# Three shared accumulators in the attention, and the weight sums on one engine

### Which function is being tuned?

```python
x = x + layernorm(attention(layernorm(x)))
x = x + layernorm(ffn(layernorm(x)))

# inside attention, for every head:
scores = einsum('bhqd,bhkd->bhqk', q, k) * scale
attn = softmax(scores, axis=-1)
out = einsum('bhqk,bhkd->bhqd', attn, v)

# inside ffn, for w1 (4096 x 1024) and w2 (1024 x 4096):
def weight_quant(w):
    scale = 1.0 / clip(mean(abs(w)), 1e-05)
    return clip(round(w * scale), -1, 1) / scale
```

### What does the change do?

It has two parts. In the attention, the three accumulators become one ring: chunk `qc` of a pair takes number `2*qc mod 3` for head A and `(2*qc+1) mod 3` for head B, in the order accA, accA2, accB. So the chunks of a pair take A0 B1, A2 B0, A1 B2, A0 B1, and the next pair begins with A0 B1 again. Each first matmul waits for the last copy out of the accumulator that it writes. The order of the copies stays. In the weight preparation, all eight sums are taken by VectorE, where every second one was ScalarE's.

```diff
@@ quant_weight
-                redv = [0] * max(2, nbatch)
+                redv = []
                 sv.wait(SY)
                 sv.wait(G)
-                ss.wait(SY)
-                ss.wait(G)
-                last_s = 0
                 for c in range(nbatch):
-                    sl = c % 2
-                    eng = SY if sl == 0 else G
                     if c >= 2:
-                        if sl == 0:
-                            sv.wait(eng, redv[c - 2])
-                        else:
-                            ss.wait(eng, redv[c - 2])
-                    lv = dstg[sl].inc(eng.dma_start(
...
+                        sv.wait(SY, redv[c - 2])
+                        sv.wait(G, redv[c - 2])
+                    eng = SY if c % 2 == 0 else G
+                    lv = dstg[c % 2].inc(eng.dma_start(
...
-                    if sl == 0:
-                        dstg[sl].wait(V, lv)
-                        redv[c] = sv.inc(V.tensor_reduce(
-                            nrm[:, c % 16:c % 16 + 1], stg[sl][:, 0:bw],
-                            axis=AX.X, op=OP.add, apply_absolute_value=True))
-                    else:
-                        dstg[sl].wait(S, lv)
-                        ss.wait(S)
-                        redv[c] = last_s = ss.inc(S.activation(
-                            qh16[:, 0:bw], stg[sl][:, 0:bw], AF.Abs,
-                            accum_out=nrm[:, c % 16:c % 16 + 1]))
+                    dstg[c % 2].wait(V, lv)
+                    redv.append(sv.inc(V.tensor_reduce(
+                        nrm[:, c % 16:c % 16 + 1], stg[c % 2][:, 0:bw],
+                        axis=AX.X, op=OP.add, apply_absolute_value=True)))
                 sv.wait(V)
-                ss.wait(V, last_s)
@@ attention
-                    epivA = [0, 0]
-                    epivB = 0
+                    accr = [accA, accA2, accB]
+                    epivN = [0, 0, 0]
...
-                        accAd = accA if qc % 2 == 0 else accA2
+                        accAd = accr[(2 * qc) % 3]
+                        accBd = accr[(2 * qc + 1) % 3]
                         if kt == 0:
-                            sv.wait(TE, epivA[qc % 2])
+                            sv.wait(TE, epivN[(2 * qc) % 3])
                         TE.matmul(accAd[:], dc4[:, kt, 0:65], ptil[pl][:, 0:512],
                                   start=(kt == 0), stop=(kt == NKT - 1))
                         if kt == 0:
-                            sv.wait(TE, epivB)
+                            sv.wait(TE, epivN[(2 * qc + 1) % 3])
                         avv3[pl] = st.inc(TE.matmul(
-                            accB[:], dc4[:, kt, 65:130], ptil[pl][:, 512:1024],
+                            accBd[:], dc4[:, kt, 65:130], ptil[pl][:, 512:1024],
                             start=(kt == 0), stop=(kt == NKT - 1)))
...
                             V.tensor_copy(lbufB[0:1, qc * 512:(qc + 1) * 512],
-                                          accB[64:65, :])
-                            epivB = sv.inc(V.tensor_copy(
+                                          accBd[64:65, :])
+                            epivN[(2 * qc + 1) % 3] = sv.inc(V.tensor_copy(
                                 tmpB[p % 2][:, qc * 512:(qc + 1) * 512],
-                                accB[0:64, :]))
+                                accBd[0:64, :]))
                             V.tensor_copy(lbufA[0:1, qc * 512:(qc + 1) * 512],
                                           accAd[64:65, :])
-                            epivA[qc % 2] = epiv = sv.inc(V.tensor_copy(
+                            epivN[(2 * qc) % 3] = epiv = sv.inc(V.tensor_copy(
                                 attA[0:64, p * T + qc * 512:p * T + (qc + 1) * 512],
                                 accAd[0:64, :]))
```

More of the change, by code:

```diff
@@ L255, in quant_weight @@
                 bw = nb * width
-                redv = [0] * max(2, nbatch)
+                redv = []
                 sv.wait(SY)
                 sv.wait(G)
-                ss.wait(SY)
-                ss.wait(G)
-                last_s = 0
                 for c in range(nbatch):
-                    sl = c % 2
-                    eng = SY if sl == 0 else G
                     if c >= 2:
-                        if sl == 0:
-                            sv.wait(eng, redv[c - 2])
-                        else:
-                            ss.wait(eng, redv[c - 2])
-                    lv = dstg[sl].inc(eng.dma_start(
-                        stg[sl][:, 0:bw].rearrange("p (c n) -> p c n", n=width),
+                        sv.wait(SY, redv[c - 2])
+                        sv.wait(G, redv[c - 2])
+                    eng = SY if c % 2 == 0 else G
+                    lv = dstg[c % 2].inc(eng.dma_start(
+                        stg[c % 2][:, 0:bw].rearrange("p (c n) -> p c n", n=width),
                         src_h[c * nb * 128:(c + 1) * nb * 128, :].rearrange(
                             "(c p) n -> p c n", p=128)), 16)
-                    if sl == 0:
-                        dstg[sl].wait(V, lv)
-                        redv[c] = sv.inc(V.tensor_reduce(
-                            nrm[:, c % 16:c % 16 + 1], stg[sl][:, 0:bw],
-                            axis=AX.X, op=OP.add, apply_absolute_value=True))
-                    else:
-                        dstg[sl].wait(S, lv)
-                        ss.wait(S)
-                        redv[c] = last_s = ss.inc(S.activation(
-                            qh16[:, 0:bw], stg[sl][:, 0:bw], AF.Abs,
-                            accum_out=nrm[:, c % 16:c % 16 + 1]))
+                    dstg[c % 2].wait(V, lv)
+                    redv.append(sv.inc(V.tensor_reduce(
+                        nrm[:, c % 16:c % 16 + 1], stg[c % 2][:, 0:bw],
+                        axis=AX.X, op=OP.add, apply_absolute_value=True)))
                 sv.wait(V)
-                ss.wait(V, last_s)
                 sv.inc(V.tensor_reduce(nrm[:, 20:21], nrm[:, 0:nbatch],
```

### Where does the old version spend its time?

How to read it: one execution, slowest core, us unless ns; L and a number is a source line. 1 busy time by engine, 2 the same in 40 slices (tenths; PEclk the granted TensorE clock), 3 DMA queues, 4 the chain that set the end, 5 groups by cost and what they waited for, 6 DMA issues and landing times. The chain is left out here.

```text
span 4678.4 us, 42229 instructions; the slowest of 8 cores (4650.8 to 4678.4 us)
## 1 busy us (share of the span) xinstructions
PE 2843.7 (61%) x12366; PEld 1057.6 (23%) x12366; DVE 2017.5 (43%) x3528; ACT 1876.2 (40%) x2171; POOL 51.7 (1%) x94
## 2 busy tenths in 40 slices
PE   0000487888882332878888842328886886376777
PEld 0000232222220111332222211113332332132333
DVE  1223343564645444343464644434443444334333
ACT  0223235878871221338887822212221221424232
POOL 0000000000000000000000000000000000100000
PEclk9999998999995665999998966659997997688888
DMA  7776110000001222000000002241111111432231
GB/s 202 260 273 220 57 34 1 3 3 5 3 5 45 68 70 86 28 14 1 5 3 5 3 23 68 68 135 46 46 52 56 47 50 43 156 104 94 99 117 68
DMA packets 154953, 311.69 MB, mean 67 GB/s; under 512 B 65445, under 2 KB 98277, under 8 KB 150630
## 3 DMA queue, kind: packets, MB, share of 16 engines
q1 hardware_dynamic: 139946, 235.54, 15.4%
q0 software_dynamic: 14784, 73.44, 4.7%
HBM read 206.16 MB, written 98.60 MB: 65 GB/s over the span
## 5 line engine op out<-in xcount | busy, mean ns | idle before, releaser
L715 ACT ACTIVATE ptil<-sc,negM 128x1024 bf16<-128x1024 f32 x1024 | 1044.2, 1150 | 209.3 <-PE sc L654 208.5
L728 PE MATMUL accB<-ptil,vres 128*65 128x512 bf16 x1024 | 399.2, 390 | 57.8 <-DVE tmpB L738 57.8
L651 PE MATMUL sc<-qres,kres 64*128 64x512 bf16 x1024 | 396.4, 388 | 52.6 <-ACT ptil L715 4.5
L724 PE MATMUL accA<-ptil,vres 128*65 128x512 bf16 x1024 | 426.0, 416 | 1.0 <-ACT ptil L715 0.8
L654 PE MATMUL sc<-qres,kres 64*128 64x512 bf16 x1024 | 407.6, 398 | 0.0
L1199 PE MATMUL p2a<-w2q,ring 128*128 128x512 bf16 x1024 | 239.1, 397 | 179.2 <-DVE outt L1216 154.0
L1025 ACT ACTIVATE hsb<-pcA,convb_s 128x512 bf16<-128x512 f32 x128 | 88.0, 687 | 525.5 <-PE pcA L1016 485.5
L888 PE MATMUL pw<-ident,xqtm 128*128 128x128 bf16 x256 | 32.4, 307 | 418.2 <-DVE xqtm L879 418.2
L992 PE MATMUL pwA<-xqd,w1q 128*128 128x512 bf16 x1024 | 245.1, 382 | 44.3 <-DVE hsc L1001 44.3
L159 ACT ACTIVATE stat<-stat 128x1 f32<-128x1 f32 x128 | 25.5, 199 | 576.3 <-DVE stat L154 576.3
L736 DVE COPY lbufB<-accB 1x512 f32<-1x512 f32 x64 | 43.8, 685 | 487.2 <-PE accB L728 472.8
(11 more groups left out here) (202 smaller groups left out, 4220.6 us busy)
## 6 DMA issues: line engine op xcount, KB each, us to landing
hs_sp<-hsb SPq DMA_DIRECT2D x64, 512.0 KB, 2.7
ring<-hs_sp SPq DMA_DIRECT2D x8, 4096.0 KB, 15.3
wstg<-w1t SPq DMA_DIRECT2D x8, 2048.0 KB, 11.5
wstg<-w1t POOLq DMA_DIRECT2D x8, 2048.0 KB, 13.7
wstg<-w2t SPq DMA_DIRECT2D x8, 2048.0 KB, 11.9
wstg<-w2t POOLq DMA_DIRECT2D x8, 2048.0 KB, 13.3
xra<-x SPq DMA_DIRECT2D x32, 512.0 KB, 3.6
xrb<-x SPq DMA_DIRECT2D x32, 512.0 KB, 4.4
```

What stands on the lines that cost most here:

```text
L651: TE.matmul(sc[sl][:, 0:512], kc_[0:64, kt * 128:(kt + 1) * 128], qc_[0:64, qc * 512:(qc + 1) * 512], start=True, stop=True, tile_position ...
L715: expv[pl] = ss.inc(S.activation(ptil[pl][:], sc[sl][:], AF.Exp, bias=negM[:, p:p + 1], scale=1.0))
L724: TE.matmul(accAd[:], dc4[:, kt, 0:65], ptil[pl][:, 0:512], start=(kt == 0), stop=(kt == NKT - 1))
L728: avv3[pl] = st.inc(TE.matmul(accB[:], dc4[:, kt, 65:130], ptil[pl][:, 512:1024], start=(kt == 0), stop=(kt == NKT - 1)))
```

### What were the times without the change?

| what | before |
|---|---|
| time, median of 3 runs | 4680.44 us (4676.54 to 4737.34) |
| profiled execution, time | 4679.96 us |
| profiled execution, span of the slowest core | 4678.4 us |
| PE busy / ACT busy / DVE busy | 2843.7 / 1876.2 / 2017.5 us |
| exponential (L715), 1024 times | busy 1044.2 us, idle before 209.3 us, 208.5 of it for the scores (L654) |
| first value matmul of head B (L728) | TensorE idle before it 57.8 us, released by the copy of L738 |
| first value matmul of head A (L724) | TensorE idle before it 1.0 us |

### What did the forecast say?

The prediction took ScalarE's exponentials to bound the attention, where the larger part acts. It summed 4680 + 88 + 3 + 5 = 4776 us, 8 times in 10 between 4755 and 4815 us, with 0.57 for slower by over 2%.

### Faster or slower?

The kernel now needs 4.4% more time.

| what | before | after |
|---|---|---|
| time, median | 4679.39 us (10 runs) | 4880.48 us (9 runs, 4866.88 to 4954.28) |
| ratio | | 1.0443, 95% interval 1.0416 to 1.0469 |
| span of the profiled core | 4678.4 us | 4878.3 us |
| mean granted TensorE clock of that core | 0.863 | 0.836 |
| first to last exponential, first sequence | 625.7 us | 724.6 us |

In some executions, whatever the kernel, the cores of one die get a lower clock and the time is longer, as in the 4954.28 us above, and the ratios leave those out.

What follows compares the result with a forecast made beforehand.

Steps and rivals of the forecast that it cites:

- the ring doesn't remove a wait but makes it longer: Attention chunk starts: each chunk begins after the fourth copy instead of the second, 1.42 us later.
- ScalarE can't make it up: Attention: ScalarE runs without a gap for the rest of each chunk, so the later starts cost 88 us over 2 x 31 boundaries.
- 88 + 3 us: Attention: 88 us from inner chunk boundaries, plus 3 us from head A's matmul also waiting at 14 boundaries between pairs.
- The rival by which half of it would be regained: Attention: TensorE's matmuls could outrun the exponentials, so only half of the 88 us appears, 4730 us; no separate chance given.
- The estimate of 0.2 us more at the boundaries between pairs: Attention: head A's matmul now stands behind the wait too, 0.2 us at each of 14 boundaries, 3 us in all.
- the sums: Weight preparation: VectorE's 4.42 us replace ScalarE's 3.62 us and blocks can queue, but both wait for DMA; 5 us for both weights.
- its far case: Attention boundaries: a longer wait lowers TensorE's clock, about 1 us more at each, 4840 us; no separate chance given.
- one gap among dense matmuls is shorter than what stood ahead of the row in which the clock had fallen: Attention boundaries: the reason given against the lower clock, seen at 0.62 with TensorE 0.36 us busy in 2 us.

### Why was the prediction wrong, and where it was right?

**The main cause, as measured.** With a shared ring of three accumulators every chunk of the attention starts after the fourth of VectorE's copies instead of the second. TensorE's wait at a chunk's start grows from 0.92 to 2.33 us. That costs 89 us over 62 boundaries. In or just after the longer wait TensorE's granted clock falls from 1.00 to 0.50, at 49 of the 62 boundaries of the slowest core, and this costs 111 us more. With the wait filled by eight useless matmuls the clock stayed at 1.00, and the two attention stages together took 1342.1 us, against 1452.7 us with the change and 1253.4 us before.

**Right: the ring doesn't remove a wait but makes it longer.** The prediction read from the order of the accumulators that each boundary waits for the last copy, 1.42 us later than before. The trace has 1.41 us (2.33 against 0.92) within a pair. Over all 62 boundaries TensorE's waits grew from 58.8 to 150.5 us. With the old accumulators but the copies swapped, so that head B is read out last, the kernel took 4881.98 us, as slow as with the ring. With the ring and the copies swapped, so that most boundaries wait only for the second copy, it took 4711.14 us.

**Right: ScalarE can't make it up.** 88 + 3 us were summed for the attention. With the clock held up by the extra matmuls the two stages were 88.7 us longer than before, and ScalarE's idle time at the 62 boundaries went from 40.0 to 130.9 us. The rival by which half of it would be regained, for 4730 us, is out. The estimate of 0.2 us more at the boundaries between pairs is seen as well: with the clock up ScalarE's idle there is 2.26 us instead of 2.04.

**Right in size, off the main path: the sums.** 5 us were taken for the sums of both weights on VectorE alone. With the whole change the first exponential came 5.4 us later, with the sums moved alone 2.9 us.

**Wrong: the clock was set aside.** The prediction named the fall of the clock as its far case, at 1 us for each boundary and 4840 us in all, and argued it away: one gap among dense matmuls is shorter than what stood ahead of the row in which the clock had fallen. That step failed. One gap of 2.33 us among dense matmuls (2.66 us between pairs) was enough at 49 of 62 boundaries, in the gap itself at 33 and up to 1.8 us after it at 16; with the wait filled, at none. So a term of 110.6 us was put at nothing in the sum. The price of the far case was mis-sized too: 110.6 us over 62 boundaries is 1.8 us each, or 2.3 us for each of the 49 falls, not 1. The prediction gives no working for its 1 us. The longer idle time at the boundary and in the steps directly behind it is 71.0 us, or 1.1 us each, and alone would bear it out. On top of that come the softmax's normalizations, which run four steps later and leave ScalarE idle for 13.2 us when the clock is already low, where before it was 10.7 to 11.6, 23.9 us in all, and the exponentials, which take 1.11 instead of 1.01 us when they have to wait, 15.6 us in all. The predicted 4776 us plus the 111 us of the clock are 4887 us; measured were 4880.

The trace of the kernel before had the warning. The clock fell in each of its 14 normalizations, though no wait of TensorE there is longer than 1.65 us. Two of these waits end at 1202.16 and 1204.88 us, with 1.1 us of matmuls between them, and the mean clock from 1203 to 1205 us was 0.62 (start us, us, engine, line, op, tiles, [idle before]):

```profile
1202.16 0.61 PE L677 MATMUL pib<-invrA,ones1f 1*64 1x512 f32 x1 [1.65 <-DVE invbB L687]
...
1204.88 1.08 PE L677 MATMUL pib<-invrA,ones1f 1*64 1x512 f32 x1 [1.64 <-DVE invbB L687]
```

A planned wait of 2.33 us is longer than each of those. It is not longer than both together, so these rows could not have settled what a single gap does, but they gave no ground to put its cost at nothing. The Trainium skill, "TensorE: Matmul & The Clock Gate", section "What's actually happening", says that the granted clock depends on how busy TensorE has been of late, and that it has two values, half and full. The traces here agree: the recorded clock is 0.50 or 1.00 throughout, and a mean such as 0.92 belongs to a window in which it changed.

### What carries over to other kernels?

When accumulators rotate, write down for each first matmul which copy frees its bank, and let the next user take the one that is copied out first; with the same three banks in a ring, the order of four copies was worth 169 us here (4880.48 against 4711.14). Price a TensorE wait in two parts, the wait itself and the slow stretch behind it, and look up in the trace what waits have already brought the clock down. Sharing banks in a ring is no gain in itself: even with the better order of copies it took 4711.14 us, against 4679.39 us before. What ends the wait is VectorE, which empties the banks; a fourth bank was not tried.

### What did the runs show of the hardware?

- A single wait of 2.33 us between dense matmuls brought the clock from 1.00 to 0.50, and it stayed there for over 5 us after work began again. But not always: at 13 of the 62 boundaries of the same core the clock stayed up. One of them, with the same wait, in timeline and windows (window, us, busy of PE, PEld, DVE, ACT, POOL, then mean clock, DMA share, GB/s):

```profile
936.81 0.38 PE L715 MATMUL accA<-ptil,vres 128*65 128x512 bf16 x1 [2.33 <-DVE attA L730]
...
937.67 16.18 ACT L701 ACTIVATE ptil<-sc,negM 128x1024 bf16<-128x1024 f32 x16 [2.04 <-PE sc L640]
```

```profile
935.00:937.00 2.00, 0.19 (x1) 0.11 (x1) 1.62 (x3) 0.62 (x1) 0.00 (x0) 1.00 0.00 0
937.00:939.00 2.00, 2.00 (x11) 0.58 (x10) 0.00 (x0) 1.33 (x2) 0.00 (x0) 1.00 0.00 0
```

- Work that computes nothing made the kernel faster: eight matmuls per boundary, 496 in all, took 95 us off the changed kernel (4880.48 to 4785.38). One matmul in the middle of the wait took off 45 us (4835.3). Where a real matmul stood between two waits of 1.25 and 1.04 us, the clock stayed up at 11 to 14 of 14 boundaries, depending on the core. That matmul, the eight and the one differ in how long and when TensorE works in the wait; which of these counts is open.
- VectorE's copies out of PSUM took 0.69 us for 1 partition of 512 elements and 0.68 us for 64, so the two copies of a softmax's sums cost as much of each boundary's wait as the two of the heads' outputs.
